# A state-space layer scanned beside expert tiles: decays in two pairs with their own table loads, a later first scan, first tiles beside the first routing

### What does this kernel compute?

```python
x = x + 0.5 * _L0_ffn_ref(_layernorm(x), ...)   # route, all experts, weighted sum, shared expert
x = x + _L0_attn_ref(_layernorm(x), ...)        # the scan
x = x + 0.5 * _L0_ffn_ref(_layernorm(x), ...)

# _L0_ffn_ref: E = 64 experts of inner width 88, 8 groups, best 4 groups, then best 8 experts
scores = sigmoid(x @ gate_w.T)                  # rw: the weights of the chosen experts, else 0
expert_out = vmap(lambda gw, uw, dw: silu(x @ gw.T) * (x @ uw.T) @ dw.T)(Wg, Wu, Wd)
out = einsum('eth,te->th', expert_out, rw) + shared

# _L0_attn_ref: D = 128 channels, N = 64 states
u = x @ W_up + b_up; left, right = split(u, 2)
x = silu(conv(left)); delta = softplus(x @ W_delta + b_delta)
Bm = x @ W_B + b_B; Cm = x @ W_C + b_C
dA = exp(delta[..., None] * -exp(A_log)); dBx = delta[..., None] * Bm[:, :, None, :] * x[..., None]
h = dA_t * h + dBx_t; y_t = einsum('bdn,bn->bd', h, C_t)     # over time
gated = (y + D_skip * x) * silu(right); return gated @ W_down + b_down
```

### What was edited?

The decays of the next macro are made in two pairs, at the macro's first and third slot, each pair between an exponential and a silu table load. VectorE does two inflows and two scans before the product of the first slot and two before that of the third; GpSimd's terms follow in the same slots, and routing parts move to the slots between. The first scan is at slot 74 instead of 66; its delta is made at slot 63 as before. The first job's routing goes beside slots 0 to 4 instead of before slot 0, its transposed weights are laid out in slot 5, its first down products go in slots 6 to 11, and the conversion of the weights to halves is placed anew. The waits for some loads and replicated rows are split.

```diff
+HIGHS = {2: 2, 4: 3, 5: 4, **{QUAD * (c - 3): c for c in range(5, QUADS)}}
+LOWS = {1: 1, 5: 2, 6: 3, **{QUAD * (c - 2): c for c in range(4, QUADS)}}
...
-FIRST_SLOT, LAST_SLOT = 66, 664
+FIRST_SLOT, LAST_SLOT = 74, 664
...
-FIRST_STEPS = (MEAN, VAR, SCALE, LOGITS, TURN, LAY)
-PARTS = (((2, 0, 4, True),), ((2, 4, 13, True), (3, 13, 15, False)), ((2, 15, 18, True),),
-         ((2, 18, 19, False), (3, 19, 22, True)), ((2, 22, 27, True),))
+FIRST_STEPS = (MEAN, VAR, SCALE, LOGITS)
+PARTS = (((1, 0, 4, True),), ((1, 4, 13, True), (3, 13, 15, False)), ((1, 15, 18, True),),
+         ((1, 18, 19, False), (3, 19, 22, True)), ((1, 22, 27, True),))
...
-EXPONENTIALS = sorted({*map(macro_start, range(MACROS)), *EXTRA.values()})
+EXPONENTIALS = sorted({*(macro_start(m) + s for m in range(MACROS) for s in (0, 2)), *EXTRA.values()})
...
+for _slot, *_part in ((0, 0, 9), (1, 9, 15), (2, 15, 18), (3, 18, 22), (4, 22, ROUTE_STEPS)):
+    prepare_at(_slot, 0, ROUTE, *_part, False)
+prepare_at(5, 0, TURN)
+prepare_at(5, 0, LAY)
...
     j, i = divmod(slot, TILES)
+    if slot <= 11:
+        return {6: (0,), 7: (1,), 8: (2, 3), 9: (4,), 10: (5, 6), 11: (7, 8)}.get(slot, ())
...
             def replicate(n):
-                sp.wait_ge(s_dl, n + 1)
-                sp.wait_ge(s_dx, n + 1)
                 if n >= 2:
                     sp.wait_ge(s_scan, WAYS * SETS * (n - 1))
-                for k, src in enumerate((m_sq, m_cent)):
-                    for c in range(WAYS):
-                        for s in range(WAYS):
-                            sp.dma_start(rep[n % 2][WAYS * k + c][s * CH:(s + 1) * CH, :],
-                                         src[c * CH:(c + 1) * CH, :]).then_inc(s_rep[n % 2], 16)
+                sp.wait_ge(s_dl, n + 1)
+                for c in range(WAYS):
+                    for s in range(WAYS):
+                        sp.dma_start(rep[n % 2][c][s * CH:(s + 1) * CH, :], m_sq[c * CH:(c + 1) * CH, :])\
+                            .then_inc(s_rep[n % 2], 16)
+                sp.wait_ge(s_dx, n + 1)
+                for c in range(WAYS):
+                    for s in range(WAYS):
+                        sp.dma_start(rep[n % 2][WAYS + c][s * CH:(s + 1) * CH, :], m_cent[c * CH:(c + 1) * CH, :])\
+                            .then_inc(s_rep_x[n % 2][c], 16)
...
-            def decays(u):
+            def decays(u, half):
...
-                for c in range(WAYS):
+                for c in (2 * half, 2 * half + 1):
...
-                        decays(0)
-                    if m is not None and s == 0 and m < MACROS - 1:
-                        decays(m + 1)
+                        decays(0, 0)
+                        decays(0, 1)
+                    if m is not None and s in (0, 2) and m < MACROS - 1:
+                        decays(m + 1, s // 2)
                     act.preload_act_table_set("silu_and_others")
                 silu(t)
...
-            prepare(0, ROUTE, 0, ROUTE_STEPS)
-            low_halves(1)
             for t in range(SLOTS):
                 m, s, n_slots = IN_MACRO.get(t, (None, 0, 0))
-                if m is not None and s == 0:
-                    for c in range(2):
+                if m is not None and s in (0, 2):
+                    for c in (s, s + 1):
                         dbx(m, c)
                         scan(m, c)
                 prod(t)
-                if m is not None and s < 2:
-                    dbx(m, 2 + s)
-                    scan(m, 2 + s)
...
-                if m is not None and s == 0:
-                    term(m, 0)
-                    term(m, 1)
+                if m is not None and s in (0, 2):
+                    term(m, s)
+                    term(m, s + 1)
...
-                if m is not None and s in (1, 2):
-                    term(m, 1 + s)
```

More of the change, by code:

```diff
@@ L71 @@
 ROUTE_STEPS = 27
-FIRST_STEPS = (MEAN, VAR, SCALE, LOGITS, TURN, LAY)
-PARTS = (((2, 0, 4, True),), ((2, 4, 13, True), (3, 13, 15, False)), ((2, 15, 18, True),),
-         ((2, 18, 19, False), (3, 19, 22, True)), ((2, 22, 27, True),))
+FIRST_STEPS = (MEAN, VAR, SCALE, LOGITS)
+PARTS = (((1, 0, 4, True),), ((1, 4, 13, True), (3, 13, 15, False)), ((1, 15, 18, True),),
+         ((1, 18, 19, False), (3, 19, 22, True)), ((1, 22, 27, True),))
 EXTRA = {"first job": 11, "first block": 54, "first decays": 63, "last job": LAST_SLOT + 11}
-STARTS = sorted([*range(16, FIRST_SLOT - 10, 5), 58, 62, *map(macro_start, range(MACROS)), *range(LAST_SLOT + 11, SLOTS, 1)])
-EXPONENTIALS = sorted({*map(macro_start, range(MACROS)), *EXTRA.values()})
+STARTS = sorted([*range(16, 54, 5), *range(58, FIRST_SLOT, 4), *map(macro_start, range(MACROS)), *range(LAST_SLOT + 11, SLOTS, 1)])
+EXPONENTIALS = sorted({*(macro_start(m) + s for m in range(MACROS) for s in (0, 2)), *EXTRA.values()})
 PREPARE = {}
@@ L95 @@
     prepare_at(_exp + (4 if _last else 6), _j, LOGITS)
-    for _start, _parts in zip([s for s in STARTS if s >= _exp + (3 if _last else 4)], PARTS):
+    for _start, _parts in zip([s for s in STARTS if s >= _exp + (4 if _last else 5)], PARTS):
         for _behind, *_part in _parts:
-            _at = _start + _behind
+            _at = _start + (1 if _last else _behind)
             prepare_at(_at, _j, ROUTE, *_part)
@@ L211, in macaron @@
         s_x = [sem(f"x_loaded{k}") for k in range(2)]
-        s_gate_w, s_small, s_wd = sem("gate_weights_loaded"), sem("small_loaded"), sem("wd_loaded")
+        s_centre, s_gate_w, s_small = sem("centre_loaded"), sem("gate_weights_loaded"), sem("small_loaded")
+        s_wd = [sem(f"wd_loaded{k}") for k in range(2)]
         s_stage = [sem(f"stage_loaded{c}") for c in range(QUADS)]
@@ L236, in macaron @@
             "delta_ready", "dx_ready", "b_high", "b_low", "bc_ready"))
-        s_rep, s_bcst = [[sem(f"{name}{k}") for k in range(2)] for name in ("replicated", "bc_stored")]
+        s_rep, s_bcst = [[sem(f"{name}{k}") for k in range(2)] for name in ("delta_replicated", "bc_stored")]
+        s_rep_x = [[sem(f"dx_replicated{k}_{c}") for c in range(WAYS)] for k in range(2)]
         s_crow = [sem(f"c_row_loaded{k}") for k in range(C_RING)]
@@ L321, in _ @@
             load(s_x[0], (x_block(0), x_in[:, 0:BLK]))
-            load(s_gate_w, (centre[:, :], centre_in), (eye[:, :], eye_in), (gate_w_sb[:, :], gate_wt), (gate_b_sb[:, :], gate_bias),
+            load(s_centre, (centre[:, :], centre_in))
+            load(s_gate_w, (eye[:, :], eye_in), (gate_w_sb[:, :], gate_wt), (gate_b_sb[:, :], gate_bias),
                  (eye16[:, :], eye16_in), (row_of_expert[:, :], row_of_expert_in))
@@ L326, in _ @@
             half = TILES * P // 2
-            load(s_wd, (wd[:, 0:half], wd_in[:, 0:half]))
+            load(s_wd[0], (wd[:, 0:half], wd_in[:, 0:half]))
             for c in range(2, QUADS):
                 load_quad(c)
-            load(s_wd, (wd[:, half:], wd_in[:, half:]))
+            load(s_wd[1], (wd[:, half:], wd_in[:, half:]))
             load(s_x[1], (x[:, BLK:], x_in[:, BLK:]))
@@ L513, in add @@
                 i.then_inc(s_yacc, 1)
-            pe.wait_ge(s_gate_w, 16 * 6)
+            pe.wait_ge(s_centre, 16)
             pe.wait_ge(s_const, 2)
             for step in FIRST_STEPS:
+                if step == SCALE:
+                    pe.wait_ge(s_gate_w, 16 * 5)
                 prepare(0, step)
@@ L529, in _ @@
                         project(FINISH[t][0])
-                if t == 0:
-                    pe.wait_ge(s_wd, 32)
                 for d in downs_at(t):
+                    if d in (0, TILES // 2):
+                        pe.wait_ge(s_wd[d // (TILES // 2)], 16)
                     down(d)
@@ L587, in mixer_step @@
                     if n:
-                        act.wait_ge(s_rep[(n - 1) % 2], 16 * 2 * WAYS * WAYS * ((n - 1) // 2 + 1))
+                        act.wait_ge(s_rep[(n - 1) % 2], 16 * WAYS * WAYS * ((n - 1) // 2 + 1))
+                        for c in range(WAYS):
+                            act.wait_ge(s_rep_x[(n - 1) % 2][c], 16 * WAYS * ((n - 1) // 2 + 1))
                     act.activation(m_cent[:, :], bank[:, at(("m_mean", n)), :], ACT.Copy).then_inc(m_cented, 1)
@@ L629, in softplus @@
                 act.activation(m_cent[:, :], m_cent[:, :], ACT.Ln, bias=1.0).then_inc(s_sp, 1)
-            def decays(u):
+            def decays(u, half):
                 n, q = divmod(u, SETS)
                 if q == 0:
-                    act.wait_ge(s_rep[n % 2], 16 * 2 * WAYS * WAYS * (n // 2 + 1))
-                for c in range(WAYS):
+                    act.wait_ge(s_rep[n % 2], 16 * WAYS * WAYS * (n // 2 + 1))
+                for c in (2 * half, 2 * half + 1):
                     if u >= D_RING:
@@ L661, in _ @@
             high_halves(1)
-            prepare(0, TURN)
-            prepare(0, LAY)
-            high_halves(2)
             for t in range(SLOTS):
@@ L683, in _ @@
                         act.wait_ge(s_aneg, 2)
-                        decays(0)
```

(23 more changed lines are left out.)

### What does the profiler show before the change?

How to read it: one execution, slowest core, us unless ns; L and a number is a source line. 1 busy time by engine, 2 the same in 40 slices (tenths; PEclk the granted TensorE clock), 3 DMA queues, 4 the chain that set the end, 5 groups by cost and what they waited for, 6 DMA issues and landing times. The chain is left out here.

```text
span 2154.6 us, 25410 instructions
## 1 busy us (share of the span) xinstructions
PE 1959.6 (91%) x7776; PEld 811.5 (38%) x7776; DVE 1698.9 (79%) x2689; ACT 1228.5 (57%) x1803; POOL 1614.8 (75%) x1527
## 2 busy tenths in 40 slices
PE   6995999899999989899899989998999899999999
PEld 3442343333333433334333333343333333333444
DVE  5643988888789888898889879888898698997533
ACT  3433666655666556666566666565656566664322
POOL 2653887888679878887788878777888688888554
PEclk9998999999999999999999999999999999999999
DMA  6002000201021001100120002000200021000000
GB/s 230 1 1 54 20 20 20 60 20 21 24 54 25 18 17 48 41 20 20 36 53 16 20 26 58 25 15 25 59 21 20 25 59 25 20 25 15 1 6 5
DMA packets 43770, 68.58 MB, mean 32 GB/s; under 512 B 13937, under 2 KB 14833, under 8 KB 43249
## 3 DMA queue, kind: packets, MB, share of 16 engines
q1 hardware_dynamic: 43632, 66.95, 11.7%
HBM read 45.93 MB, written 4.19 MB: 23 GB/s over the span
## 5 line engine op out<-in xcount | busy, mean ns | idle before, releaser
L934 POOL TENSOR_TENSOR hid<-hid,rw 128x512 f32<-128x512 f32 x704 | 894.6, 1278 | 379.8 <-DVE hid L824 259.4
L645 ACT ACTIVATE silu_g<-bank 128x512 f32<-128x512 f32 x736 | 427.4, 596 | 734.4 <-PE bank L392 728.2
L392 PE MATMUL bank<-hid,wd 128*128 128x512 f32 x1472 | 766.5, 605 | 4.6 <-POOL hid L934 2.5
L824 DVE SCALAR_TENSOR_TENSOR hid<-bank,silu_g 128x512 f32<-128x512 f32 x736 | 495.3, 680 | 329.3 <-PE bank L392 187.0
L945 POOL TENSOR_TENSOR arena<-arena 128x512 f32<-128x512 f32 x512 | 652.4, 1277 | 75.8 <-DVE arena L852 52.0
L392 PE MATMUL bank<-xh,wg_high 128*128 128x512 f16 x1472 | 444.4, 384 | 67.5 <-ACT silu_g L645 60.5
L392 PE MATMUL bank<-xh,wu_high 128*128 128x512 f16 x1472 | 442.8, 383 | 64.5 <-DVE hid L824 35.8
L842 DVE TENSOR_TENSOR bank<-bank,arena 128x512 f32<-128x512 f32 x512 | 354.8, 693 | 53.3 <-PE bank L392 30.1
L638 ACT ACTIVATE arena<-arena,a_neg 128x512 f32<-128x512 f32 x512 | 327.2, 710 | 31.6 <-DMA arena<-m_cent 30.5
L852 DVE TENSOR_TENSOR_SCAN arena<-arena,carry,bank 128x512 f32<-128x512 f32 x256 | 327.7, 1280 | 9.0
L392 PEld LDWEIGHTS bank<-hid,wd 128*128 128x128 f32 x1472 | 275.1, 193 | 136.7 <-issue 34.9
(11 more groups left out here) (104 smaller groups left out, 839.7 us busy)
## 6 DMA issues: line engine op xcount, KB each, us to landing
arena<-bc_rows SPq DMA_DIRECT2D x512, 64.0 KB, 2.1
arena<-m_sq SPq DMA_DIRECT2D x128, 64.0 KB, 2.0
arena<-m_cent SPq DMA_DIRECT2D x128, 64.0 KB, 2.0
arena<-weights_in SPq DMA_DIRECT2D x11, 512.0 KB, 10.6
wd<-wd_in SPq DMA_DIRECT2D x2, 1472.0 KB, 12.3
bc_rows<-bc_sb SPq DMA_DIRECT2D x8, 256.0 KB, 2.1
out<-x SPq DMA_DIRECT2D x8, 256.0 KB, 2.2
x<-x_in SPq DMA_DIRECT2D x1, 1792.0 KB, 20.9
```

Of the source, the lines that this page charges most:

```text
L392: return pe.matmul(dst, lhsT, rhs, start=start, stop=stop)
L645: act.activation(silu_g[:, t % S_RING * BLK:(t % S_RING + 1) * BLK], bank[:, at(("g", t)), :], ACT.Silu, scale=1.0 / WS).then_inc(s_silu, 1)
L824: dve.scalar_tensor_tensor(hid[:, t % H_RING * BLK:(t % H_RING + 1) * BLK], bank[:, at(("u", t)), :], 1.0 / WS if i < ROUTED_TILES else 1. ...
L934: pool.tensor_tensor(h, h, rw[:, j % 2 * BLK:(j % 2 + 1) * BLK], ALU.mult).then_inc(s_hid, 1)
```

### How long did it take before?

| | |
|---|---|
| median of 3 executions (lowest, highest) | 2158.41 us (2153.18, 2161.89) |
| the profiled execution's own time | 2156.45 us |
| span of its records | 2154.6 us |
| busy in the span: PE, DVE, ACT, POOL | 91%, 79%, 57%, 75% |
| busy from 415 to 815 us: PE, DVE, ACT, POOL | 365.0, 341.6, 243.3, 313.3 us of 400 |
| busy from 120 to 215 us: PE | 71.5 us of 95 |
| ACT_TABLE_LOAD | 132 at L671 and 132 at L687, 1283 ns each |
| inflow (L842), scan (L852), product (L824) on DVE, mean | 693; 1220 to 1280; 680 ns |
| TensorE's waits: for silu (L645), for the product (L824) | 105.7 us, 45.1 us |

### Did it help?

The edit cost 2.8% of the run time.

| | before | after |
|---|---|---|
| median time | 2158.39 us (6 runs) | 2218.66 us (6 runs, 2216.24 to 2223.93) |
| ratio | | 1.0281, 95% interval 1.0264 to 1.0298 |
| span of the profiled execution | 2154.6 us | 2217.2 us |
| first scan to end of last scan | 211.6 to 1984.2 us: 1772.6 us | 211.6 to 2046.7 us: 1835.0 us |
| mean granted TensorE clock | 0.983 | 0.964 |

A forecast was written before the change was run, and what follows sets the result against it. TensorE, busy 91% of the scan stretch, came first, with VectorE, GpSimd and ScalarE close enough to stall it. Opening 9, first decays 14 and steady stage 45 us make 68 us: 2158 - 68 = 2090 us, range 2035 to 2150 us.

The forecast's parts named there:

- the order of VectorE's work: Scan stage: two scans and a product on VectorE per gap, about 4.6 us, come in a more even order; no separate size.
- the 45 us gained net in the steady stage: Scans after the first decays: 45 us gained of the remaining 81 us of silu waits and VectorE's waits behind them.
- The split: ScalarE's decays before each macro: 5.16 us block becomes two of about 3.84 us, under two tiles (4.3 us).
- VectorE's own waits: Steady stage: VectorE's waits behind TensorE's silu waits shrink too, counted within the 45 us net, no size of their own.
- The other side: Scan stage: ScalarE at 80% also waits for VectorE, silu falls behind, 102 us lost; about 2235 us; slower 0.14.
- The opening: Before the first tiles: TensorE's 11.2 us wait for the first routing goes; 9 us gained with GpSimd's backlog counted.
- the first decays: Before the first scans: eight tiles, 17 us of TensorE, fill the 24.7 us silu wait; 14 us gained.

### Why was the prediction wrong?

**The main cause of the 60 us.** The change moved VectorE's scans and routing parts and GpSimd's terms (its multiplies by the C rows), so that GpSimd multiplies while VectorE does routing steps and Newton steps (three tiny steps that refine a layer norm's reciprocal root), and those steps then wait for the multiply to end. VectorE's busy time grew by 97 us with no instruction more, TensorE's wait for VectorE's product from 45.1 to 132.0 us. Added up one by one, VectorE's instructions took 87 us more, 47 us of it in routing and 29 us in Newton steps. Shown three ways: with GpSimd held back around those steps the changed kernel took 2124.7 us instead of 2218.7, and VectorE was busy for 73 us less. With the whole old order put back it took 2092.8 us. And that faster kernel, with GpSimd's waits for the routing taken out and nothing reordered, took 2157.2 us, VectorE busy for 69 us more.

**How the collision looks.** A step of four elements that reads two operands from SBUF took 0.16 us with GpSimd idle and 1.20 us beside a 1.27 us multiply; the routing product with the denominators, 256 columns, took 0.43 us alone and 1.23 us beside one. Steps that read one operand from PSUM did not change: the product 680 ns before and after, the scans 1220 and 1280 ns. The Trainium skill, "SBUF — State Buffer", section "Who interferes with whom", says that a VectorE instruction with two SBUF inputs contends with a GpSimd instruction that reads SBUF, and calls the pair of ports they share an exclusive lock. For steps with two such inputs the traces agree, with the numbers above. The runs do not tell which port it is.

**Step that failed: the order of VectorE's work was counted as a gain.** The prediction said that two scans and a product per gap, about 4.6 us of VectorE, come in a more even order, and gave the order no price. It costed each instruction at its duration in the kernel before, where GpSimd waits for the routing parts and so leaves them short. The code showed these waits, and the trace showed 119 us of them (56.4, 33.5, 21.9 and 7.6 us by the step waited for); the question what GpSimd does during the moved steps was not asked. In the new order GpSimd still waits for routing 112 us, but too late: by the code it still has the two terms and the multiply by the routing weights of the slot before to do when VectorE starts the routing part (one routing product began at 377.06 us and took 1.24 us, while GpSimd went from a term, which ended at 376.79, to that multiply, which ended at 378.02). With the wait put ahead of that multiply most of VectorE's steps were short again (2124.7 us). What came in place of the 45 us gained net in the steady stage was a new order that cost 126 us (2218.7 us against 2092.8 with the old one).

**The split was right, in size and in its main mechanism.** The prediction took the two shorter blocks of decays, with two more table loads a macro, for 45 us net. Alone on the kernel before it gave 51 us (2108.4 us), and inside the changed kernel, with the bad order, 42 us (2260.9 us without it). The block that delays silu fell from 5.16 to 3.95 us, and with the split alone TensorE's wait for silu from 105.7 to 66.2 us. So 328 us more of table loads on ScalarE bought time: TensorE waits less for the shorter block. VectorE's own waits, which the prediction had counted into the 45 us, gave nothing: TensorE's wait for the product stood at 48.6 us against 45.1. In their place TensorE's busy time fell by 16 us, at a mean granted clock of 0.989 instead of 0.983.

**The other side was named with the wrong cause.** The prediction gave slower a chance of 0.14, with ScalarE, loaded with more table loads and executing in order, falling behind with silu, at about 2235 us. The time came near by luck, the cause did not: the kernel with only the split is faster by 51 us, and in the changed kernel TensorE waits less for silu, not more.

**The opening and the first decays, 9 + 14 us, came to 16 us.** The prediction counted 9 us for routing the first tokens beside the first tiles, and 14 us for filling the wait before the first decays with eight more tiles. With split decays and the old order, the kernel with the later scans and the early tiles took 2092.8 us and that without them 2108.4 us. The first decays' 24.7 us wait went (the longest left is 4.1 us). The opening gave nothing; it lost about 5 us: TensorE's 11.2 us wait for the routing became one of 11.09 us for the rest of x, needed by the second job's mean in slot 2, and the first job's last sum on VectorE started at 145.4 us instead of 140.2 us. The prediction looked only at the wait that it removed, not at the next load in line.

**What the sum would have been.** The old order with all the rest of the change took 2092.8 us, against a forecast of 2090 us for the whole. That the two are so close is partly luck: the split gave 6 us more than counted, the opening and the first decays 7 us less. The new order then adds 126 us (2218.7 - 2092.8). Of that, 94 us went when GpSimd was held clear; the other 32 us are the order's in some other way, or steps that still overlap, which these runs leave open. The granted clock fell too, from 0.983 to 0.964, and stood at 0.989 in the three split kernels in which TensorE waited least for VectorE's product. TensorE's own 7776 matmuls took 37 us more in the changed kernel than with the old order (1985.8 against 1948.6 us), so part of the 126 us may come with the clock; that is not shown, since it was not varied by itself. Where the routing waits alone were taken out, it hardly moved (0.989 to 0.986), and 57 of the 64 us show as TensorE's wait for VectorE's product (54.9 to 111.9 us).

### What carries over to other kernels?

A duration read from a trace holds for the neighbours that the instruction had there: before moving VectorE steps that read two operands from SBUF, look up what GpSimd does in their new place, and move its wait along with them. A wait on an engine off the critical path can be what keeps a critical engine's steps short; 64 us hung on GpSimd's waits for the routing here. When a change has several parts, price each by its own wait, and look behind a wait that is removed for the next thing the engine needs.

### What was not expected of the hardware?

A step on 4 elements a partition can take 1.20 us instead of 0.16 us for a GpSimd multiply beside it, so the tiniest VectorE steps lose most: the middle Newton step of the expert layers went from a mean of 369 to 1079 ns. It also hits a step with one SBUF tensor: the cast of the routing weights to 16 bits took 1.24 us beside a multiply and has a mean of 294 ns in the kernel before.
